# Earlier routing of the first two batches, and the last attention batch joined before the third batch is routed, in the second of eight layers

## The diff under test

Stages of batches 0 and 1 move to earlier steps. Batch 0's norm and front now stand in the unit of batch 1, batch 1's in that of batch 2, and their routing follows at the start of the next unit. EPILOGUE of this attention layer is moved so that a batch's output is added before step 5's stages. In the unit of batch 3 the stages "ends", "rows" and "values" of the first half stand up to one step later. Batch 2 is routed on VectorE inside `routed_layer`, after batch 3's heads are joined and divided; its rank stands on TensorE behind the first quad's transposition. The points at which GpSimd breaks its scatters to make a norm's deviation move with it.

```diff
 ROUTED_PLACES = {
-    1: {("stats", 0): (0, 7.1, 0)},
-    2: {("norm", 0): (0, 0.5, 0), ("front", 0): (1.2, 0, 1.5), ("R", 0): (2.5, 2.5, 3), ("rank", 0): (3.5, 0, 0),
-        ("slots", 0): (0, 3.5, 0), ("stats", 1): (0, 7.1, 0)},
-    3: {("norm", 1): (0, 0.1, 0), ("front", 1): (0.5, 0, 1), ("R", 1): (1.5, 1.5, 2), ("rank", 1): (2.5, 0, 0),
-        ("slots", 1): (0, 2.5, 0), ("stats", 2): (0, 3.2, 0), ("norm", 2): (0, 3.4, 0), ("ends", 0): (6.5, 3.6, 0),
-        ("front", 2): (5.5, 0, 5.5), ("rows", 0): (0, 5.5, 0), ("values", 0): (0, 5.6, 0), ("R", 2): (7.2, 7.2, 7), ("rank", 2): (7.6, 0, 0),
-        ("slots", 2): (0, 7.6, 0)},
+    1: {("stats", 0): (0, 5.1, 0), ("norm", 0): (0, 6.5, 0), ("front", 0): (7.2, 0, 7.2)},
+    2: {("R", 0): (0.5, 0.6, 2), ("rank", 0): (1.5, 0, 0), ("slots", 0): (0, 1.9, 0),
+        ("stats", 1): (0, 5.1, 0), ("norm", 1): (0, 6.5, 0), ("front", 1): (7.2, 0, 7.2)},
+    3: {("R", 1): (0.5, 0.6, 2), ("rank", 1): (1.5, 0, 0), ("slots", 1): (0, 1.9, 0),
+        ("stats", 2): (0, 3.2, 0), ("norm", 2): (0, 4.1, 0), ("ends", 0): (6.5, 4.6, 0),
+        ("front", 2): (6.2, 0, 6.2), ("rows", 0): (0, 6.5, 0), ("values", 0): (0, 6.6, 0), ("R", 2): (7.2, 99, 99)},
 }
...
-EPILOGUE = {0: (3.5, 7, 7), (0, 3): (0.2, 3, 3), 2: (3.5, 5, 6), ...
+EPILOGUE = {0: (1.5, 4, 5), (0, 3): (0.2, 3, 3), 2: (3.5, 5, 6), ...
...                                                      # TensorE, routed_layer
-                more = {1: lambda: front(L, NB - 1), 2: lambda: route(L, NB - 1),
+                more = {0: lambda: routed_rank(L, NB - 2), 1: lambda: front(L, NB - 1), 2: lambda: route(L, NB - 1),
...                                                      # VectorE, routed_layer
                 join_heads(*prev)
                 divide_heads(*prev)
-                for n in range(2):
-                    routed_first_weights(n)
+                routed_first_weights(0)
+                routed_route(L, NB - 2)
                 add_out(*prev)
                 front_stats(L, NB - 1)
+                routed_first_weights(1)
+                routed_slots(L, NB - 2)
...                                                      # ScalarE, routed_layer
-                more = {1: lambda: front(L, NB - 1), 3: lambda: routed_exps(L, NB - 1), 22: first_of_next}
+                more = {0: lambda: routed_exps(L, NB - 2), 1: lambda: front(L, NB - 1), 3: lambda: routed_exps(L, NB - 1),
+                        22: first_of_next}
...                                                      # GpSimd
                 if (which, L, b) == ("in", 1, 1):
-                    routed_scatter(0, range(0, 7))
+                    routed_scatter(0, range(0, 6))
                 if (which, L, b) == ("in", 1, 2):
-                    routed_scatter(0, range(7, 16))
-                    routed_scatter(1, range(0, 4))
+                    routed_scatter(0, range(6, 16))
+                    routed_scatter(1, range(0, 3))
                 if (which, L, b) == ("in", 1, 3):
-                    routed_scatter(1, range(4, 16))
-                    routed_scatter(2, range(0, 7))
+                    routed_scatter(1, range(3, 16))
+                    routed_scatter(2, range(0, 5))
                 if (which, L, b) == ("in", 2, 0):
-                    routed_scatter(2, range(7, 16))
+                    routed_scatter(2, range(5, 16))
```

More of the change, by code:

```diff
@@ L99 @@
 }
-EPILOGUE = {0: (3.5, 7, 7), (0, 3): (0.2, 3, 3), 2: (3.5, 5, 6), (2, 1): (0.9, 6, 6), (2, 2): (0.2, 2, 3), (2, 3): (0.5, 5, 5),
+EPILOGUE = {0: (1.5, 4, 5), (0, 3): (0.2, 3, 3), 2: (3.5, 5, 6), (2, 1): (0.9, 6, 6), (2, 2): (0.2, 2, 3), (2, 3): (0.5, 5, 5),
             6: (3.5, 7, 7), 7: (3.5, 8, 8)}
```

## What the kernel has to compute

```
def _L0_ffn_ref(hidden_states, router_w, router_b, w1, b1, w2, b2):   # E=16, K=4
    logits = hidden_states @ router_w + router_b
    topw, topi = jax.lax.top_k(softmax(logits), K)
    topw = topw / jnp.sum(topw, axis=-1, keepdims=True)
    ...
    def body(acc, expert):
        hmid = jax.nn.gelu(x @ w1e + b1e, approximate=False)
        return (acc + (hmid @ w2e + b2e) * ce[:, None], None)
...
x = x + _L0_xcond_ref(_layernorm(x, axis=-1), ctx_1024, ctx_1024, ...)
x = x + _L0_ffn_ref(_layernorm(x, axis=-1), ...)
x = x + _L1_xcond_ref(_layernorm(x, axis=-1), ctx_1024, ctx_1024, ...)
```

## The kernel as it stood

| what | value |
|---|---|
| time, median of 3 (range) | 954.84 us (952.17 to 957.17) |
| profiled execution, time / span | 960.25 / 958.2 us |
| granted TensorE clock, whole span | 0.85 |
| busy, TensorE / VectorE / ScalarE / GpSimd | 714.0 / 573.7 / 348.6 / 253.9 us |
| 92 to 124 us (unit of batch 2): TensorE busy, clock | 23.10 us of 32, 0.88 |
| 124 to 172 us (unit of batch 3 and handover): TensorE busy, clock | 25.58 us of 48, 0.57 |
| same stretch: GpSimd busy, VectorE busy | 32.75 us, 26.43 us |
| 172 to 338 us (the expert quads): TensorE busy, clock | 118.83 us of 166, 0.80 |

### Its profile

How to read it: one execution, slowest core, us unless ns; L and a number is a source line. 1 busy time by engine, 2 the same in 40 slices (tenths; PEclk the granted TensorE clock), 3 DMA queues, 4 the chain that set the end, 5 groups by cost and what they waited for, 6 DMA issues and landing times.

```text
span 958.2 us, 13153 instructions
## 1 busy us (share of the span) xinstructions
PE 714.0 (75%) x3874; PEld 464.4 (48%) x3874; DVE 573.7 (60%) x1924; ACT 348.6 (36%) x629; POOL 253.9 (26%) x304
## 2 busy tenths in 40 slices
PE   2677873658947776667866776867998778789998
PEld 1233331647937651223446665456665423346665
DVE  6656647225513463577453547797867766878754
ACT  6255411334523333434432422212323365543321
POOL 2240267460071517152133432142012110100000
PEclk9979865777977875878788877797989999999999
DMA  5273022333434234022522210002254111044440
GB/s 162 66 235 128 14 69 75 96 115 109 134 105 108 82 105 109 3 79 77 191 61 70 74 49 0 1 1 75 91 157 147 50 50 50 3 89 99 98 103 12
DMA packets 76527, 80.08 MB, mean 84 GB/s; under 512 B 9420, under 2 KB 63365, under 8 KB 75178
## 3 DMA queue, kind: packets, MB, share of 16 engines
q1 hardware_dynamic: 58922, 62.59, 22.9%
q0 software_dynamic: 5120, 10.50, 3.7%
q10 hardware_dynamic: 12416, 6.16, 2.3%
HBM read 49.99 MB, written 23.12 MB: 76 GB/s over the span
## 4 chain that ended last, share of the span: by engine, by line
PE 47%; DVE 23%; issue 14%; ACT 6%; another core or an unknown queue 3%; POOL 2%; SPq 2%; DMA 1%; ACTq 1%; DVEq 0%; POOLq 0%
PE psum_all L956 5%; PE psum_all L972 4%; DVE s_nmx L1393 4%; PE psum_all L723 4%; PE psum_all L747 4%; PE psum_all L725 3%; PE psum_all L862 2%; PE psum_all L849 2%; PE psum_all L851 2%; PE psum_all L704 2%; ACT s_hT L2191 2%; PE psum_all L797 2%; PE psum_all L663 2%; PE psum_all L1063 2%
## 5 line engine op out<-in xcount | busy, mean ns | idle before, releaser
L2191 ACT ACTIVATE s_hT<-psum_all 77x1024 f32<-77x1024 f32 x96 | 96.1, 1018 | 60.7 <-PE psum_all L725 45.1
L1393 DVE TENSOR_REDUCE s_nmx<-psum_all 128x4 f32<-128x308 f32 x192 | 83.1, 473 | 51.2 <-PE psum_all L704 48.6
L2638 POOL TENSOR_SCALAR s_vare<-s_mv 128x4 f32<-128x4 f32 x40 | 11.8, 294 | 375.9 <-DVE s_mv L1280 375.6
L723 PE MATMUL psum_all<-s_t,s_ks 128*77 128x512 bf16 x192 | 86.1, 449 | 11.0 <-ACT s_hT L2191 6.0
L725 PE MATMUL psum_all<-s_t,s_ks 128*77 128x512 bf16 x192 | 84.8, 442 | 0.0
L704 PE MATMUL psum_all<-s_ks,s_t 128*128 128x308 bf16 x192 | 56.6, 341 | 33.8 <-DVE s_nmx L1393 19.6
L747 PE MATMUL psum_all<-s_hT,s_v 77*32 77x512 f32 x384 | 59.3, 693 | 28.3 <-ACT s_hT L2191 26.8
L2548 POOL DMA_INDIRECT s_w<-routed_y,s_cT x64 | 61.7, 963 | 68.5 <-issue 68.5
L972 PE MATMUL psum_all<-s_arena,s_hT 128*128 x376 | 62.0, 301 | 21.2 <-issue 20.2
L2534 POOL DMA_INDIRECT routed_x<-s_x_normed,s_cT x64 | 62.9, 982 | 51.1 <-DVE s_cT L1613 32.8
L2296 ACT ACTIVATE s_hT<-psum_all,s_cols 128x128 f32<-128x128 f32 x188 | 51.2, 383 | 48.4 <-PE psum_all L956 31.1
(11 more groups left out here) (309 smaller groups left out, 1487.6 us busy)
## 6 DMA issues: line engine op xcount, KB each, us to landing
s_t<-q_parts SPq DMA_DIRECT2D x66, 128.0 KB, 2.9
routed_y<-s_hT ACTq DMA_DIRECT2D x22, 256.0 KB
s_ks<-s_att SPq DMA_DIRECT2D x72, 77.0 KB, 2.1
q_parts<-s_qparts SPq DMA_DIRECT2D x11, 384.0 KB
s_arena<-in_w SPq DMA_DIRECT2D x2, 2048.0 KB, 11.9
s_arena<-choices SPq DMA_DIRECT2D x4, 1024.0 KB, 5.6
s_arena<-gates SPq DMA_DIRECT2D x8, 512.0 KB, 8.0
s_w<-gates SPq DMA_DIRECT2D x8, 512.0 KB, 8.4
```

Source lines behind the costliest of these rows:

```text
L723: pe.matmul(PS[0:SK, k + y, :], KS1[:, h, keys], T1[:, u % QS, h // HPG, :], start=True, stop=False)
L1393: read(job, dve.tensor_reduce(nmx[:, u % 2, i, HPG * g:HPG * g + HPG], PS[:, k, 0:HPG * SK].rearrange("p (h s) -> p h s", h=HPG), AX.X, AL ...
L2191: read(("S", L, b, p), nc.scalar.activation(Eexp[:, (PAIRS * u + p) % ES, :, :], PS[0:SK, k:k + 2, :], ACT.Exp))
```

## A guess before measuring

The prediction took a chain through GpSimd between attention and the expert quads to bound the kernel. 954.8 us less 10 to 11 us, that gain cut by 1 us, gave 945.5 us, range 939 to 952 us (8 times in 10).

## On the chip

Slower: a run takes 0.79% more time than it did.

The changed kernel is slower. Its median is 960.87 us (955.74 to 969.3, 13 runs), that of the kernel before in the same session 953.6 us (951.26 to 957.17, 13 runs). The ratio is 1.0079, 95% interval 1.0054 to 1.0105, so about 7.5 us were lost where 9 were forecast as a gain.

The account below looks back on a forecast made before the run.

Parts of the forecast that it names:

- Batch 1's first scatter: On GpSimd, between attention and the expert quads: it starts near 127 us instead of 137.33 us, 10 us earlier.
- Batch 1's scatters keep their 21.8 us: On GpSimd: batch 1's scatters take 21.8 us as before, so the last ends near 149 us.
- The first quad 11.0 us behind the last scatter: On TensorE: the first quad's transposition stays 11.0 us behind batch 1's last scatter, starting near 159 or 160 us.
- Batch 3's attention leaves the path: Second chain, TensorE and VectorE: waits of 4.51 us and 6.9 us go, so it ends before 159 us.
- 1 us taken off for batch 2's late rank: At the first quad: batch 2's rank waits on TensorE, delaying batch 3's deviation on GpSimd; gain cut by 1 us.
- The way to the other side that I named: Attention units: VectorE waits at early places, batch 2's late scatters stall batch 3's front; about 960 us, slower chance 0.07.

## Review

### Why the prediction was wrong

The main cause: the early places gained nothing at batch 1's scatters on GpSimd, whose in-order chain of scatters decides when expert rows can be loaded, and the breaks set for them made it wait. The change makes GpSimd stop after 6 scatters of batch 0 and 3 of batch 1 to compute a norm's deviation, and there it stood 3.11 and 3.21 us, because the statistics came later than those counts assume: at 115.7 and 140.2 us, where a second trace of the kernel before has them at 113.4 and 135.9 us, although those of batch 1 now stand two steps earlier in the program. Batch 1's scatters ended at 158.7 us, against 154.7 us in that second trace. With these two breaks set two scatters later, and nothing else changed, the ratio fell from 1.0079 to 1.0014 (interval 0.9983 to 1.0044), so most of the loss is shown to be theirs (each ratio is against the kernel before in its own session; the way from the breaks to the end of the kernel is read from single traces). With the early places alone the ratio was 1.0084, with the earlier join alone 1.0006: the loss belongs to the first part of the change.

Point by point:

- **Batch 1's first scatter, forecast at 127 us instead of 137.3, since its norm leaves the stretch and GpSimd is free by then.** It came at 133.9 us, and this is the first step that failed. The second trace of before has 132.9 us, so where 10 us were to be won, 1.0 us was lost. (The trace that the forecast read had a lower granted clock, 0.65 against 1.00 from 104 to 112 us, and stood 4.4 us later as a whole: its batch 0 began at 112.1 us against 107.7. That shift touches both times of the forecast, not the gain.) Two premises were wrong. The norm of batch 1 ran at 117.6 us against 118.1, half a us earlier, because the deviation that it waits for was made at 116.5 us against 116.9, and that waits for the statistics, which came late in an attention unit that had slipped: its last multiplication by the values started on TensorE at 116.4 us against 109.6. And GpSimd was not free: batch 0's scatters began 2.3 us earlier (105.5 against 107.7) but with the wait at the break ended at 130.2 us against 129.6. Batch 1's rank on TensorE was over at 127.9 us; its slots ran on VectorE only at 131.9 us, 1.8 us after the last scatter of batch 0. Between those two times VectorE and ScalarE stood on nothing that the trace names, and TensorE, after its last scores at 128.8 us, waited for ScalarE. The second trace of before has the same wait of VectorE, 2.75 us long. I had taken the routing as a chain that depends on its own inputs alone.
- **Batch 1's scatters keep their 21.8 us.** They took 24.8 us, 3.21 of them a wait at the second break. I had read from the diff that the breaks move, and never asked when the statistics for each would be ready.
- **The first quad 11.0 us behind the last scatter.** Mis-sized, to the good: it was 5.5 us (158.7 to 164.2). SyncE issued its eight loads in 4.45 us with GpSimd idle, against 11.3 us under GpSimd's scatters in the second trace of before. The first quad thus started 1.6 us earlier than in that trace, despite the late scatters. This is why the loss can't be read at the first quad.
- **Batch 3's attention leaves the path, as TensorE loses its wait of 4.51 us for batch 1's norm and VectorE joins the heads earlier.** The second half held: the join came 3.9 us ahead of the second trace of before (151.19 against 155.1). The first half did not pay: the wait fell to 1.46 us, but the last multiplication by the values began at 146.8 us, 1.5 us later than before (145.3), as the units had slipped. And TensorE then waited 8.10 us for the first quad's rows, so these waits were not the ones that ended last. With this part alone the kernel measured 1.0006.
- **1 us taken off for batch 2's late rank.** Mis-sized. GpSimd stood idle 8.41 us until batch 2's slots, batch 3's deviation came at 173.5 us against 167.0 us in the second trace of before, TensorE stood 5.47 us ahead of batch 3's front, and batch 3's scatters started 6.6 us later. That start is what the second half of the quads needs: from it to the first gather of the expert results pass 69.5 to 71.0 us in all eight traces. With the earlier join alone, where batch 1's scatters end at 154.2 us, batch 3's start only 2.7 us later. With the early places alone, where batch 2 is routed as before, they start 7.2 us later all the same, as the first quad itself does by 6.6 us. So the early places with their breaks are enough for the loss, and the late rank alone is not. Nor is the late end of batch 1's scatters alone: with the rank put ahead of the first quad they ended at 159.2 us all the same, batch 3's started at 195.5 us, and the whole change measured 1.0019. So this is the second lever on the same chain. With batch 3's deviation put first, which shortens the wait on TensorE but leaves the scatters late, it measured 1.0066: this fits that the scatters matter, not the front.
- **The way to the other side that I named** (VectorE waits at the new places and slows the attention units, about 960 us) had the time right and the place in part. The attention units did slip: on TensorE the last multiplication by the values started 6.8 us later in batch 2's unit than in the second trace of before, and 1.5 us later in batch 3's, although a wait of 4.51 us had shrunk to 1.46. VectorE stood 4.42 us ahead of batch 1's slots at their new place, where it had stood 2.75, and batch 2's statistics came 4.2 us late behind that. But by the ratios the slip costs time mostly through GpSimd's breaks: the kernel with the breaks two scatters later keeps all the early places, the same multiplication of batch 2 is late there too (123.3 us in its one trace), and it measured 1.0014. How much of the slip comes from the order of the stages and how much from TensorE's clock, which was lower in two stretches (0.72 and 0.57 against 1.00), is open.

What stays open: the two levers were each tried alone, and neither brought a gain over the kernel before. Whether both together would was not tried.

The chain of the kernel after in the stretch where the gain of the first quad was lost, as start, length, what:

```profile
170.44 5.47 issue
...
183.94 0.77 issue
...
185.13 0.29 issue
...
185.69 0.47 issue
...
186.52 1.78 issue
...
188.67 1.71 issue
190.38 2.97 PE psum_all L955 x13
```

Here "issue" is time in which the engine waited for nothing that the profile names. The 5.47 us are the front of batch 3, whose norm began on VectorE only at 174.65 us. The five holes from 183.94 to 190.38 us add up to 5.0 us, and end 1.9 us after the last scatter of batch 2 (188.5 us). In the second trace of before those scatters were over at 179.4 us.

### What to carry to other kernels

An in-order engine that serves two customers, here bulk scatters and small results that others wait for, has to be scheduled by when its inputs arrive: whenever producers are moved, ask at each break which wait ends last there, and count the scatters between breaks again. An earlier step is not an earlier time: the statistics of batch 1 were moved up two steps and came 2.3 us later, as the steps ahead of them took longer. And before a time is built on one trace, see whether its execution lies within the timed runs. The one here was 3 us above the highest of them, and its times at the scatters stood 4.4 us later than in a second trace of the same kernel; against the first trace alone batch 1's scatters would seem to start 3.4 us earlier after the change, against the second they start 1.0 us later.

### What the runs showed of the hardware

While GpSimd issues indirect scatters, the other engines pass through stretches in which nothing that the trace knows of holds them ("remote" stands for another core or a queue that the profile can't name; the kernel runs on one core). The timelines of the kernel after around 130 us, VectorE and ScalarE; TensorE stood 4.16 us behind ScalarE until 132.99 us:

```profile
131.93 0.22 DVE L1599 SCALAR_TENSOR_TENSOR s_combine<-s_consts,psum_all 128x64 f32<-128x64 f32 x1 [4.42 <-remote]
```

```profile
131.83 1.93 ACT L2192 ACTIVATE s_hT<-psum_all 77x1024 f32<-77x1024 f32 x2 [4.07 <-remote]
```

Both start again within 0.1 us of each other, TensorE 1.2 us later, and GpSimd's scatters of batch 0 had ended at 130.2 us. In all eight traces of this study batch 1's slots ran 1.3 to 1.9 us after the last scatter of batch 0 (in the trace with the later breaks the rank alone explains it). TensorE's windows in the second trace of before tell the same (busy us of the stretch first, the granted clock third from the end): from 203 to 211 us, under batch 3's scatters, which ended at 211.2 us, it was busy 2.33 us of 8, and from 217 to 223 us 6.00 of 6.

```profile
203.00:211.00 8.00, 2.33 (x6) 1.18 (x5) 0.69 (x1) 0.58 (x1) 6.17 (x7) 0.50 0.25 79
...
217.00:223.00 6.00, 6.00 (x49) 5.93 (x48) 3.64 (x14) 3.17 (x10) 0.00 (x0) 0.86 0.59 172
```

SyncE is slower there too: it issued eight loads in 4.45 us with GpSimd idle in the kernel after (first fence), and in 11.32 us under GpSimd's scatters in the second trace of before (second fence).

```profile
160.65 4.45 SPq L2730 DMA_DIRECT2D s_h<-routed_x  x8
```

```profile
156.99 11.32 SPq L2728 DMA_DIRECT2D s_h<-routed_x  x8
```

What holds the engines is not shown. The Trainium skill, page "Runtime: NRT & Kernel Launch", section "Instruction fetch mechanics", says that each sequencer fetches its next block of instructions through a DMA queue of its own, and that the cost of crossing a block is mostly hidden. The waits here are not hidden. A fetch that stands behind the scatters would look like this, but no run here tells it from another cause.
